# Two mixtures of experts on pairs of sequences, in 64-row tiles of TensorE

## The diff under test

Both stages work on pairs of sequences: the 64 channels of one lie on the upper partitions and those of the other on the lower, and the hidden products, the spreading of the shares and the output biases run as two products of 64 rows each (`tile_position=(D * z, 0)`). A group is eight sequences, 1024 tokens. The bias of the hidden layer moves into the Gelu instruction. The output product of an expert is issued two experts later, the scaled activations overwrite the activations, and the shares of all tokens are turned before the mixture. `turn_all`, `route` and `inner_center` are replaced here: the centered tokens are turned once, in the block that loads the weights; in the last stage the scale of the inner normalization is multiplied into `rstd`, and the logits are multiplied by its root. The loops are written out.

```diff
+def pair_front_parts(k, s, xt, router, ps, LG, TU):          # in the block that loads and centers
+    def on_vector(dve):
+        for i in range(PGROUPS):                             # PGROUPS = 8
+            if i >= 2:
+                dve.wait_ge(S["pair_made"], i - 1)
+            g = slice(8 * i, 8 * i + 8)
+            nc.vector.tensor_tensor(xs[:, i % 2].rearrange("p m (z d) -> p (m z) d", z=2), k.xc[:, g, :],
+                                    bc(k.rstd[:, g, :], [P, 8, D]), ALU.mult).then_inc(S["pair_normed"], 1)
+    def on_scalar(act):
...
+            nc.scalar.copy(xt[:, GROUP * i:GROUP * i + GROUP, :], ps[:, TU + i % 2, :]...)
+    def on_tensor(pe):
...
+            for b in range(GROUP):
+                ins = nc.tensor.transpose(ps[:, TU + i % 2, b * N:(b + 1) * N], xs[:, i % 2, b, :], k.ident[:])
...                                                           # and four products with the router, one group behind
+def share_parts(k, tag, logits, parts_t):                    # route, then the shares in three bf16 parts, turned
...
+            for i in range(PAIRS2 // 8):                     # four times: eight transposes, one copy by ScalarE
...
+def mix_pairs(k, tag, xt, parts_t, w1, w2, b1, b2x, shared):
+        HIDDEN, SPREAD, Y = 0, 4, 6
+            for z in range(2):                               # GpSimd
+                for n in range(PARTS):
+                    link(nc.gpsimd.affine_select(out=pick_f[:], ...))
...
+            for t in range(PGROUPS):                         # VectorE
+                for e in range(E):
+                    dve.wait_ge(S["spread"], E * t + e + 1)
+                    for c in range(HC):
+                        dve.wait_ge(S["active"], NH * t + HC * e + c + 1)
+                        a = act_t[:, (ALL * t + e) % 3, c]
+                        vec.tensor_tensor(a, a, ps[:, SPREAD:SPREAD + 2, :], ALU.mult).then_inc(S["scaled"], 1)
+                    if e == 1 and t > 0:
+                        gather(t - 1)                        # copies output bank 0; ScalarE copies bank 1
+                        keep(t - 1)                          # adds the turned sums to h
...
+                        nc.scalar.activation(act_t[:, (ALL * t + e) % 3, c], ps[:, HIDDEN + 2 * c:HIDDEN + 2 * c + 2, :], ACT.Gelu,
+                                             bias=b1[:, e, c:c + 1]).then_inc(S["active"], 1)
...
+            def hidden(t, e):                                # TensorE
+                for c in range(HC):
+                    n = NH * t + HC * e + c
+                    if n >= 2:
+                        pe.wait_ge(S["active"], n - 1)
+                    for z in range(2):
+                        ins = mm(ps[:, HIDDEN + 2 * c + z, :], w1[lo[z], e, c * P:(c + 1) * P], tokens(xt, t, z),
+                                 start=True, stop=True, tile_position=(D * z, 0))
+                    ins.then_inc(S["hidden"], 1)
+            def spread(t, e):
+                if E * t + e >= 1:
+                    pe.wait_ge(S["scaled"], HC * (E * t + e))
+                for z in range(2):
+                    ins = mm(ps[:, SPREAD + z, :], pick[lo[z], e, :], tokens(parts_t, t, z), start=True, stop=True, tile_position=(D * z, 0))
+                ins.then_inc(S["spread"], 1)
...
+            def output(t, e):
...
+                for z in range(2):
+                    for c in range(HC):
+                        ins = mm(ps[c * D:(c + 1) * D, Y + z, :], w2[:, e, c, :], act_t[:, (ALL * t + e) % 3, c, z, :], start=False, stop=(e == ALL - 1),
+                                 skip_group_check=True, tile_position=(0, c * D))
+                ins.then_inc(S["output"], 1)
+            def trail(n):
+                t, e = divmod(n, ALL)
+                if e == 0:
+                    if t > 0:
+                        back(t - 1)                          # waits for gather
+                    spread(t, 2)
+                    shares_of_b2(t)                          # waits for keep
+                output(t, e)
+            for n in range(ALL * PGROUPS):
+                t, e = divmod(n, ALL)
+                hidden(t, e)
+                if n >= 2:
+                    trail(n - 2)
+                if e < E and e != 2:
+                    spread(t, e)
...
 def stage_l3_ffn(k):
...
+                    link(vec.tensor_scalar(inner[:], k.sqsum[:], 1.0 / D, None, ALU.mult))
+                    link(vec.tensor_tensor(inner[:], inner[:], k.rstd[:], ALU.mult))
+                    link(vec.tensor_tensor(inner[:], inner[:], k.rstd[:], ALU.mult))
...                                                           # add LN_EPS, root on ScalarE, reciprocal
+                    link(vec.tensor_tensor(k.rstd[:], k.rstd[:], inner[:], ALU.mult))
+                    pair_vector(dve)
+                    dve.wait_ge(routed, PGROUPS)
+                    link(vec.tensor_tensor(logits[:], ps[:, 0, :].rearrange("p (s e) -> p s e", e=E), bc(root[:], [P, SEQS, E]), ALU.mult))
...
-            turn_all(k, "l3fr", xt, wr, logits)
-            route(k, "l3f", logits, share)
-        inner_center(k)
-        turn_all(k, "l3fx", xt)
-        mix_experts(k, "l3f", xt, share, w1, w2, w["L3_ffn_b2"], False)
+            share_parts(k, "l3f", logits[:], parts_t)
+        mix_pairs(k, "l3f", xt, parts_t, w1, w2, b1, b2x, False)
```

More of the change, by code:

```diff
@@ L1135, in _, with routes @@
             ins.then_inc(made, 1)
+PAIRS2 = SEQS // 2
+PGROUPS = SEQS // 8
+def pair_front_parts(k, s, xt, router, ps, LG, TU):
+    nc = k.nc
+    xs = s.sb("xs", [P, 2, GROUP, P])
+    names = "pair_normed pair_made pair_kept routed".split()
+    S = {n: s.sem(n) for n in names}
+    def on_vector(dve):
[6 more added lines that the diff above has]
+    def on_scalar(act):
+        for i in range(PGROUPS):
+            act.wait_ge(S["pair_made"], i + 1)
+            nc.scalar.copy(xt[:, GROUP * i:GROUP * i + GROUP, :], ps[:, TU + i % 2, :].rearrange("p (m n) -> p m n", m=GROUP)).then_inc(S["pair_kept"], 1)
+    def on_tensor(pe):
+        def routes(i):
+            pe.wait_ge(S["pair_kept"], i + 1)
+            for m in range(GROUP * i, GROUP * i + GROUP):
+                ins = nc.tensor.matmul(ps[:, LG, m * 16:m * 16 + 16], xt[:, m, :], router[:], start=True, stop=True)
+            ins.then_inc(S["routed"], 1)
+        for i in range(PGROUPS):
+            pe.wait_ge(S["pair_normed"], i + 1)
+            if i >= 2:
+                pe.wait_ge(S["pair_kept"], i - 1)
+            for b in range(GROUP):
+                ins = nc.tensor.transpose(ps[:, TU + i % 2, b * N:(b + 1) * N], xs[:, i % 2, b, :], k.ident[:])
+            ins.then_inc(S["pair_made"], 1)
+            if i >= 1:
+                routes(i - 1)
+        routes(PGROUPS - 1)
+    return on_vector, on_scalar, on_tensor, S["routed"]
@@ new lines, in share_parts, with _ @@
+def share_parts(k, tag, logits, parts_t):
+    nc = k.nc
+    E, PARTS = 8, 3
+    with Scope(nc, f"share{tag}") as s:
+        shape = [P, SEQS, E]
+        top = s.sb("top", [P, SEQS, 1])
+        first = s.sb("first", [P, SEQS, 1])
+        prob = s.sb("prob", shape)
+        left = s.sb("left", shape)
+        pick = s.sb("pick", [P, 2] + shape[1:])
+        weight = s.sb("weight", [P, 1, E])
+        parts = s.sb("parts", [P, PAIRS2, 2, D], BF16)
+        identb = s.sb("identb", [P, P], BF16)
+        flat = s.ps("turned", [P, 2, 8, P], BF16)
+        step, shifted, exped, made, ready, turned, kept = (s.sem(n) for n in "step shifted exped made ready turned kept".split())
+        block = s.block()
+        @block.gpsimd
+        def _(pool):
+            nc.gpsimd.iota(weight[:, 0, :], [[-1, E]], E, 0, allow_small_or_imprecise_dtypes=True).then_inc(made, 1)
+            nc.gpsimd.memset(parts[:], 0.0).then_inc(made, 1)
+        @block.scalar
+        def _(act):
+            act.wait_ge(shifted, 1)
+            nc.scalar.activation(prob[:], prob[:], ACT.Exp).then_inc(exped, 1)
+            for i in range(PAIRS2 // 8):
+                act.wait_ge(turned, i + 1)
+                nc.scalar.copy(parts_t[:, 8 * i:8 * i + 8, :], flat[:, i % 2]).then_inc(kept, 1)
+        @block.tensor
+        def _(pe):
+            pe.wait_ge(ready, 1)
+            for i in range(PAIRS2 // 8):
+                if i >= 2:
+                    pe.wait_ge(kept, i - 1)
+                for b in range(8):
+                    ins = nc.tensor.transpose(flat[:, i % 2, b], parts[:, 8 * i + b].rearrange("p z c -> p (z c)"), identb[:])
+                ins.then_inc(turned, 1)
+        @block.vector
+        def _(dve):
+            vec = nc.vector
+            link = Link(dve, step)
+            link(vec.tensor_copy(identb[:], k.ident[:]))
+            link(vec.tensor_reduce(top[:, :, 0], logits, AX, ALU.max))
+            vec.tensor_tensor(prob[:], logits, bc(top[:], shape), ALU.subtract).then_inc(shifted, 1)
+            dve.wait_ge(exped, 1)
+            dve.wait_ge(made, 2)
+            src = prob
+            for n in range(2):
```

(225 more changed lines are left out.)

257 lines of the change are left out of this document (22 added, 235 removed).

## The computation

```python
def _L2_ffn_ref(x, Wr, W1s, b1s, W2s, b2s, W1p, b1p, W2p, b2p):
    gelu = lambda t: jax.nn.gelu(t, approximate=False)
    shared = gelu(x @ W1s + b1s) @ W2s + b2s
    rw = jax.nn.softmax(x @ Wr, axis=-1)
    topw, topi = jax.lax.top_k(rw, K)                       # K = 2, E = 8
    topw = topw / jnp.sum(topw, axis=-1, keepdims=True)
    mask = jnp.sum(jax.nn.one_hot(topi, E, dtype=topw.dtype) * topw[..., None], axis=-2)
    h = gelu(jnp.einsum('bsd,edf->bsef', x, W1p) + b1p)
    priv = jnp.einsum('bsef,efd->bsed', h, W2p) + b2p
    return shared + jnp.einsum('bsed,bse->bsd', priv, mask)

def _L3_ffn_ref(x, Wr, br, ln_g, ln_b, W1, b1, W2, b2):
    logits = xt @ Wr + br                                   # xt: x as rows of 64
    ...                                                     # softmax, top 2, weights made to sum to 1
    xn = (xt - mu) * jax.lax.rsqrt(var + LN_EPS)            # an inner layernorm, of x once more
    xe = xn[None, :, :] * ln_g[:, None, :] + ln_b[:, None, :]
    h = jax.nn.gelu(jnp.einsum('end,edh->enh', xe, W1) + b1[:, None, :], approximate=False)
    y = jnp.einsum('enh,ehd->end', h, W2) + b2[:, None, :]
    ...                                                     # weighted sum of the two chosen experts

h = h + _L2_ffn_ref(_layernorm(h), ...)
h = h + _L3_attn_ref(_layernorm(h), ...)
h = h + _L3_ffn_ref(_layernorm(h), ...)
```

## Baseline

| what | before |
|---|---|
| time, median of 3 runs | 4770.31 us (4769.52 to 4771.8) |
| profiled execution: span | 4766.2 us |
| busy over the span: TensorE / VectorE / ScalarE | 3740.7 / 2824.2 / 1897.8 us |
| busy from 3300 to 3400 us (first mixture): TensorE / VectorE / ScalarE | 99.56 / 37.09 / 41.38 us, granted clock 1.00 |
| busy from 4500 to 4600 us (second mixture): TensorE / VectorE / ScalarE | 97.26 / 39.82 / 38.48 us, granted clock 1.00 |
| busy from 3120 to 3140 us (turning with routing): TensorE / VectorE / ScalarE | 16.12 / 5.88 / 3.51 us, granted clock 0.50 |

### One profiled run, no edit

How to read it: one execution, slowest core, us unless ns; L and a number is a source line. 1 busy time by engine, 2 the same in 40 slices (tenths; PEclk the granted TensorE clock), 3 DMA queues, 4 the chain that set the end, 5 groups by cost and what they waited for, 6 DMA issues and landing times. The chain is left out here.

```text
span 4766.2 us, 79933 instructions
## 1 busy us (share of the span) xinstructions
PE 3740.7 (78%) x28174; PEld 2273.7 (48%) x28329; DVE 2824.2 (59%) x4913; ACT 1897.8 (40%) x5181; POOL 495.7 (10%) x327
## 2 busy tenths in 40 slices
PE   4940069969999785999999599869998388648998
PEld 4940035548888552555555356543332255343332
DVE  8934566666665564777777666743334666544443
ACT  0100046635555222555555366624443244313333
POOL 4876300000000000011011000000000000000000
PEclk9999999979999576999999799969998699759999
DMA  0001100000000000000000000000000000000000
GB/s 32 13 22 24 26 1 0 0 5 2 0 0 2 2 0 2 1 1 0 0 0 1 5 0 0 10 0 0 0 0 0 3 0 0 9 0 0 0 0 18
DMA packets 32386, 21.51 MB, mean 5 GB/s; under 512 B 26037, under 2 KB 27318, under 8 KB 31864
## 3 DMA queue, kind: packets, MB, share of 16 engines
q0 software_dynamic: 8224, 10.50, 1.1%
q1 hardware_dynamic: 23018, 9.30, 0.8%
q10 hardware_dynamic: 1008, 0.05, 0.0%
HBM read 16.69 MB, written 3.15 MB: 4 GB/s over the span
## 5 line engine op out<-in xcount | busy, mean ns | idle before, releaser
L1951 ACT ACTIVATE l1f_probs<-psum,l1f_top 128x128 f32<-128x128 f32 x1024 | 291.8, 368 | 331.7 <-DVE l1f_top L1759 331.4
L2691 DVE TENSOR_TENSOR mixl2f_scaled<-mixl2f_act_t,psum 128x1024 f32<-128x1024 f32 x128 | 156.3, 1221 | 254.4 <-ACT mixl2f_act_t L2715 252.6
L2691 DVE TENSOR_TENSOR mixl3f_scaled<-mixl3f_act_t,psum 128x1024 f32<-128x1024 f32 x128 | 156.3, 1221 | 253.0 <-ACT mixl3f_act_t L2715 251.2
L2715 ACT ACTIVATE mixl2f_act_t<-psum 128x512 f32<-128x512 f32 x288 | 171.9, 597 | 293.5 <-PE psum L2746 290.1
L2746 PE MATMUL psum<-l2f_xt,l2f_w 128*128 (+1 forms) x576 | 287.1, 621 | 0.0
L2029 PE MATMUL psum<-l1f_keys,l1f_q 128*128 128x512 f32 x512 | 267.9, 605 | 8.2 <-issue 4.9
L2715 ACT ACTIVATE mixl3f_act_t<-psum 128x512 f32<-128x512 f32 x256 | 152.9, 597 | 279.7 <-PE psum L2746 279.7
L2746 PE MATMUL psum<-l3f_xt,l3f_w 128*128 (+1 forms) x512 | 255.2, 621 | 0.0
L1262 PE MATMUL psum<-cellcount_chot,cellcount_rhot 128*128 128x32 bf16 x2048 | 207.5, 284 | 40.1 <-DVE cellcount_chot L1250 38.5
L379 PE MATMUL psum<-ident,last_edge 128*128 128x128 f32 x1 | 0.4, 448 | 296.8 <-PEq L53 296.8
L1759 DVE TENSOR_REDUCE l1f_top<-psum 128x4 f32<-128x512 f32 x256 | 176.6, 690 | 89.9 <-PE psum L2029 81.0
(11 more groups left out here) (750 smaller groups left out, 8520.1 us busy)
## 6 DMA issues: line engine op xcount, KB each, us to landing
tok_rows<-in_L_tok_emb,tok_index POOLq DMA_INDIRECT x128, 2.4
out<-h SPq DMA_DIRECT2D x1, 2048.0 KB
cellkeys_rows<-in_L_attn_edge_index SPq DMA_DIRECT2D x1, 1024.0 KB
cellkeys_cols<-in_L_attn_edge_index SPq DMA_DIRECT2D x1, 1024.0 KB
edge_keys<-cellkeys_key SPq DMA_DIRECT2D x1, 1024.0 KB
h<-in_L_tok_emb,tok_index POOLq DMA_INDIRECT x64, 2.4
cellfind_keys<-edge_keys,cellfind_chunk POOLq DMA_INDIRECT x32, 3.2
cellfind_vals<-in_L_attn_edge_values,cellfind_chunk POOLq DMA_INDIRECT x32, 3.2
```

Of the source, the lines that this page charges most:

```text
L1951: ins = nc.scalar.activation(probs[:, u % 4, h], ps[:, SC + u % 2, h * N:(h + 1) * N], ACT.Exp, bias=top[:, u % 4, h:h + 1])
L2691: vec.tensor_tensor(scaled[:, e % 2], act_t[:, e % 3], bc(ps[:, SPREAD + e % 2, :].rearrange("p (o n) -> p o n", o=1), [P, HC, TOK]), ALU. ...
L2715: nc.scalar.activation(act_t[:, e % 3, c, :], ps[:, HIDDEN + n % HB, :], ACT.Gelu).then_inc(S["active"], 1)
```

## A guess before measuring

TensorE was taken to bound both mixtures, with the fronts wholly on the path. From 4770 us, 257 for the mixtures and 85 for the fronts came off, making about 4428; predicted 4425 us, range 4335 to 4520.

## On the chip

Change in run time: -8.5%.

| what | before | after |
|---|---|---|
| time, median | 4770.87 us, 4 runs (4769.52 to 4771.8) | 4366.94 us, 4 runs (4359.37 to 4369.55) |
| ratio, 95% interval | | 0.9152 [0.9139, 0.9165] |
| profiled execution: span | 4766.2 us | 4367.6 us |
| first mixture's stage, from the end of the stage before it to the first hidden product | 103.7 us | 73.9 us |
| first mixture, from the first hidden product to the last add to `h` | 479.7 us | 327.0 us |

The kernel became faster by 404 us, 8.5%. In the two traces the mixtures give 300.6 us and the fronts 108.1 us; 10.1 us are lost in stages that the change doesn't touch. That is a difference between executions.

A forecast was written before the change was run, and what follows sets the result against it.

The forecast's parts named there:

- the mixtures: Both mixture stages, bound by TensorE: 665 us in all after the change, 257 us less than before.
- the fronts: Work before each mixture, wholly on the path: 29 us less in the first stage, 73 in the second, net 85.
- Three terms of the sum: Expert steps at 4.3 us, 136 of them; 16 group turns at about 5 us each; work before the mixtures, net 85 us less.
- two 64-row hidden products share TensorE: In both mixtures, a pair's two 64-row tiles run side by side; hidden products and spread still take about 2.1 us a step.
- The slow case of the prediction: In the mixtures, row tiles take turns, tiling changes cost another 1 us: step 6.9 us, kernel about 4786 us; slower 0.03.
- The step of one expert over 1024 tokens: In both mixtures, an expert step over twice the tokens takes 4.3 us; 136 steps take 585 us.
- a term for changes between tilings: In each expert step, the turn between tilings, included in the estimated 4.3 us without a size of its own.
- The turns between groups: In the mixtures, TensorE waits for gather, turning back and add at 16 group turns: about 5 us each, 80 us.

## Afterwards

### Why the prediction was right

The direction, the mechanism and the range were right (4425 us forecast, 4335 to 4520; 4366.94 us measured); the gain was forecast as 345 us and came out as 404. Three terms of the sum were mis-sized, and a fall of TensorE's clock was in none of them.

The main cause is that two 64-row hidden products share TensorE. The prediction said that a pair of them takes about the time of one 128-row product. With the hidden products alone put back on all 128 rows, by weights half zero, the same eight records took 3.63 us instead of 1.81, and the kernel 4584.63 us instead of 4366.94. So 218 of the 404 us hang on this alone. The rival that the gain comes from waits taken away by trailing the outputs further is worth less, 65 us: with outputs one expert behind instead of two, the kernel took 4431.56 us, and six steps of each group waited 0.73 us for VectorE's scaling. The Trainium skill's page "TensorEngine Tiling (Array Packing)", section "Tiling Modes", says that different tiles execute weight loads and products in parallel; the trace agrees, with 1.81 us against 3.63. The slow case of the prediction, row tiles that take turns and a step of 6.9 us, did not come; its total was also added up wrongly, 4786 us where its terms make 4781.

The step of one expert over 1024 tokens was forecast at 4.3 us and took 3.91. There are 136 such steps in the two mixtures: 136 x 0.39 = 53 us too much, the largest error. The prediction took the outputs as twice the earlier 1.01 us, and added a term for changes between tilings. But the 1.01 us are two lengths of 0.43 us (the spacing of the float32 records before) and 0.15 us more, and the new outputs, 1.87 us, are four such lengths and 0.15 us more: what is not product came once and was counted twice. The hidden products with the spread took 2.04 us instead of 2.13, and no further term remained. The same page and section of the Trainium skill say that changing the tiling mode drains TensorE. A step changes it twice; its products alone, eight lengths of 0.43 us and the spread's 0.23 us, are 3.67 us by estimate, so here all changes together cost at most about 0.24 us a step.

The turns between groups were forecast at 5 us for each of 16 groups, 80 us. The 14 inside the mixtures cost 79 us, and starts and ends 16 more. The waits were where the prediction put them, 1.33 us for the gather and 0.46 us for the add, and a turn at full clock costs 4.5 us. What the prediction lacked is that in ten of the 14 the granted clock falls to between 0.50 and 0.65 after the wait for the gather, so that the outputs take 2.7 to 3.6 us instead of 1.87 and the turn costs 5.7 to 7.1 us. This fall is worth 16 us in the trace; that the 14 turns came so near 80 us is luck, as two turns too many and half a us too much for each stand in for it.

The fronts, what a stage does before its mixture, were forecast to give 85 us and gave 108.1. The mechanism held: with the inner normalization put back as passes and a second turning, the kernel took 4393.53 us, 26.6 more, and in the trace 24.4 us of passes and 8.5 us of turning stood on the path. The error was in reading the old stretches from first copy to last. With the clearing of the tiles and the barriers around them, the last stage's two turnings and its normalization were about 109 us (54.6 and 30 for the turnings, 24.5 for the normalization), where the prediction counted 93, and the first stage's turning was 55.5 us, where it counted about 49.

Last, the prediction left the other stages as they were, and they took 10.1 us longer in the profiled execution, most of it in the gathering of token rows, which varies by 6.7 us between executions of the same code. The errors sum up: 43.6 us more from the mixtures (53 in the steps, 15 less for turns, starts and ends, 6 because the old mixtures took 928 us and not 922), 23 more from the fronts and 10 less elsewhere make the 57 us between the 342 us that the terms of the sum give and the 399 us in the traces.

### What to carry to other kernels

A float32 product that contracts over 64 rows and runs alone wastes half of TensorE: its record lasts 589 ns here, one over 128 rows 592 ns. Where TensorE is busy 97 to 100% of a stage, stacking two independent inputs on the two halves of the partitions wins that time back, here 1.8 us of every step. Before counting on it, check that the engines behind keep up with the doubled pace (VectorE 2.35 us and ScalarE 2.12 us in a step of 3.91), and let the outputs trail far enough behind them: trailing by one step instead of two cost 0.73 us of waiting in most steps. When a front is read off a trace for its price, read it from barrier to barrier, not from its first copy to its last.

### What the runs showed of the hardware

TensorE's granted clock dipped inside a stage that keeps it almost wholly busy. The windows of the changed kernel at a turn, in order (us, busy of PE, PEld, DVE, ACT and POOL with counts, granted clock, DMA share, GB/s), are:

```profile
4200.90:4204.80 3.90, 3.90 (x22) 1.25 (x19) 2.35 (x2) 2.24 (x3) 0.00 (x0) 1.00 0.00 0
...
4206.70:4208.00 1.30, 0.00 (x0) 0.00 (x0) 1.25 (x2) 1.29 (x2) 0.00 (x0) 1.00 0.00 0
4208.00:4210.00 2.00, 1.99 (x18) 1.93 (x18) 0.00 (x0) 0.00 (x0) 0.00 (x0) 1.00 0.00 0
4210.00:4211.80 1.80, 1.34 (x9) 0.21 (x8) 1.76 (x3) 0.00 (x0) 0.00 (x0) 0.70 0.00 0
4211.80:4214.80 3.00, 3.00 (x12) 0.74 (x10) 1.20 (x2) 0.00 (x0) 0.00 (x0) 0.61 0.00 0
4214.80:4218.70 3.90, 3.90 (x20) 1.29 (x20) 0.00 (x0) 2.12 (x2) 0.00 (x0) 1.00 0.00 0
```

Before the fall the engine stood idle for 1.33 us, ran sixteen short records of 64 columns, and stood idle for 0.46 us more; then for about 5 us its mean clock is 0.6 to 0.7, between its levels of 1.2 and 2.4 GHz, and the outputs of that step cost 1.15 us more. But the same wait and the same records stand at all 14 turns, and at four of them the clock stays at 1.00 and the turn lasts 8.39 or 8.40 us. With outputs one expert behind it stays up at seven of 14 turns, one of them with these rows:

```profile
4297.52 2.00 PE L1376 MATMUL psum<-mixl3f_halves,mixl3f_y_t 128*128 128x64 f32 x16 [1.33 <-DVE mixl3f_y_t L1328]
...
4300.84 1.94 PE L1414 MATMUL psum<-mixl3f_act_t,l3f_w 128*64 128x512 f32 x8
```

With 128-row hidden products, which leave no wait for the gather, it slowed the outputs at none of the 14 turns. So the fall comes only at turns with the wait, but the wait alone doesn't decide it; what does stays open.

A VectorE cast was held up by a GpSimd memset. The changed kernel's timeline where the last stage's shares begin:

```profile
4019.60 3.65 DVE L1242 CAST sharel3f_identb<-ident 128x128 bf16<-128x128 f32 x1 [1.43 <-PEq L53]
4019.65 3.52 POOL L1218 MEMSET sharel3f_parts<- 128x4096 bf16 x1
4023.28 0.69 DVE L1243 TENSOR_REDUCE sharel3f_top<-l3froute_logits 128x64 f32<-128x512 f32 x1
```

The kernel before made the same cast, with GpSimd idle, in this time:

```profile
4300.82 0.23 DVE L2656 CAST mixl3f_identb<-ident 128x128 bf16<-128x128 f32 x1
```

The reduction that follows waits for it, so 3.4 us are lost here, and in the first mixture's stage, where the cast takes 3.27 us, another 3.0. The Trainium skill's page "SBUF — State Buffer", section "Who interferes with whom", says that a VectorE copy or cast in a two-port mode and a GpSimd operation exclude each other for a whole instruction; the trace agrees, since the cast ends with the memset, but no run here moved the memset to prove it.
